# Attention scores of chunks 1 to 3 as three products of high and low parts

**Profile.** How to read it: one execution, slowest core, us unless ns; L and a number is a source line. 1 busy time by engine, 2 the same in 40 slices (tenths; PEclk the granted TensorE clock), 3 DMA queues, 4 the chain that set the end, 5 groups by cost and what they waited for, 6 DMA issues and landing times. The chain is left out here.

```text
span 3484.2 us, 125333 instructions
## 1 busy us (share of the span) xinstructions
PE 3127.2 (90%) x53104; PEld 2329.9 (67%) x53104; DVE 2488.2 (71%) x6333; ACT 1943.7 (56%) x4014; POOL 1248.7 (36%) x980
## 2 busy tenths in 40 slices
PE   3999999999999999799968989999999999967998
PEld 2777777777777776577746666666666666645776
DVE  3776677767676666677657877778777777757775
ACT  1666666666666666566544555555555554525664
POOL 3333333333333333355513233332333323334554
PEclk9999999999999999899989999999999999988999
DMA  2100001000000000233300000000000000002333
GB/s 93 34 28 31 31 30 34 27 31 30 31 30 31 27 27 27 80 110 112 96 27 3 3 18 3 18 3 3 18 3 14 7 3 3 3 1 86 111 113 107
DMA packets 75861, 129.36 MB, mean 37 GB/s; under 512 B 11312, under 2 KB 21040, under 8 KB 74928
## 3 DMA queue, kind: packets, MB, share of 16 engines
q1 hardware_dynamic: 75312, 121.36, 10.9%
HBM read 85.15 MB, written 2.62 MB: 25 GB/s over the span
## 5 line engine op out<-in xcount | busy, mean ns | idle before, releaser
L673 ACT ACTIVATE a_prob<-a_s,a_shift,a_scale 128x128 f32<-128x128 f32 (+3 forms) x512 | 311.7, 613 | 238.0 <-DVE a_shift L759 226.6
L1789 POOL TENSOR_TENSOR ffn_weighed<-ffn_silu,ffn_shares 128x512 f32<-128x512 f32 x256 | 332.9, 1303 | 265.7 <-ACT ffn_silu L1753 244.7
L756 DVE TENSOR_REDUCE a_neg_max<-a_s 128x2 f32<-128x256 f32 (+3 forms) x256 | 209.2, 817 | 301.2 <-PE a_s L575 301.1
L401 POOL TENSOR_TENSOR a_k_sin<-a_k_swap,sin_swap 128x512 f32<-128x512 f32 x64 | 82.4, 1288 | 777.8 <-DMA a_k_swap<-a_k_own 777.8
L978 POOL TENSOR_TENSOR t_rstd<-t_var_eps,minus_half 128x4 f32<-128x4 f32 x96 | 97.7, 1017 | 729.9 <-DVE t_var_eps L1356 729.9
L1276 ACT COPY t_num<-t_n 128x512 f32<-128x512 f32 x96 | 56.2, 585 | 453.5 <-PE t_n L1061 453.0
L1905 DVE TENSOR_TENSOR ffn_ps_u<-ffn_weighed,ffn_ps_u 128x512 f32<-128x512 f32 x256 | 177.5, 694 | 154.1 <-POOL ffn_weighed L1789 152.9
L1426 DVE TENSOR_TENSOR t_mixed<-t_s,upto 128x512 f32<-128x512 f32 x384 | 238.3, 683 | 10.6 <-PE t_s L1037 9.0
L1753 ACT ACTIVATE ffn_silu<-ffn_ps_g 128x512 f32<-128x512 f32 x272 | 163.2, 600 | 129.1 <-PE ffn_ps_g L1643 112.9
L661 ACT COPY a_probT<-a_t 128x128 f32<-128x128 f32 (+3 forms) x512 | 193.9, 433 | 66.1 <-PE a_t L590 62.8
L1738 ACT CAST ffn_h_hi<-ffn_ps_u 128x512 fp32r<-128x512 f32 x272 | 159.3, 586 | 122.6 <-DVE ffn_ps_u L1905 117.7
(11 more groups left out here) (230 smaller groups left out, 8901.2 us busy)
## 6 DMA issues: line engine op xcount, KB each, us to landing
ffn_shares<-ffn_spread SPq DMA_DIRECT2D x256, 256.0 KB, 3.2
a_k_swap<-a_k_own SPq DMA_DIRECT2D x128, 128.0 KB, 2.1
a_y_swap<-a_y_own SPq DMA_DIRECT2D x128, 128.0 KB, 2.0
a_staged<-in_pairs SPq DMA_DIRECT2D x8, 384.0 KB, 3.0
t_next<-in_t_w SPq DMA_DIRECT2D x12, 256.0 KB, 3.1
t_next_rows<-in_t_rows SPq DMA_DIRECT2D x6, 448.0 KB, 4.2
x<-in_x SPq DMA_DIRECT2D x8, 256.0 KB, 5.1
out<-x SPq DMA_DIRECT2D x1, 2048.0 KB, 8.7
```

Source lines behind the costliest of these rows:

```text
L673: nc.scalar.activation(prob[c % 2][h][:, 0:(c + 1) * P], ps[f"s{h}"][:, 0:(c + 1) * P], ACT.Exp, bias=shift[:, k:k + 1], scale=scale[slot. ...
L756: nc.vector.tensor_reduce(neg_max[:, two], ps_s[:, :, 0:(c + 1) * P], AX.X, ALU.max, negate=True).then_inc(s["negs"], 1)
L1789: nc.gpsimd.tensor_tensor(weighed[n % 2][:], silu[n % 2][:], shares[k % RING][:], ALU.mult).then_inc(weighed_done, 1)
```

**Timings so far.**

| | us |
|---|---|
| time, median of 3 runs (3482.96 to 3488.33) | 3484.2 |
| time of the profiled execution | 3485.95 |
| span of the profiled execution | 3484.2 |
| TensorE busy | 3127.2 (90%) |
| VectorE busy | 2488.2 (71%) |
| ScalarE busy | 1943.7 (56%) |
| GpSimd busy | 1248.7 (36%) |
| score products (line 571), first and last start | 77.2 and 1388.3 |

**Computes.**

```python
Qn = _chunked(Q, KK, VK)                    # linear attention, each row divided by a norm
Qr = _rotary(Qn)
Kr = _rotary(K)
scale = 1.0 / jnp.sqrt(jnp.float32(HD))
scores = jnp.einsum('bhqd,bhkd->bhqk', Qr, Kr) * scale      # <- the products that change
scores = jnp.where(mask, scores, -jnp.inf)
attn = jax.nn.softmax(scores, axis=-1)
out = jnp.einsum('bhqk,bhkd->bhqd', attn, V)
```

**Modification.** The rotated keys and the rotated query each get a high part (a rounded copy of type fp32r) and a low part (what is left). GpSimd makes them in step `inc`: the keys' high part ahead of the power, the other three behind it. The scores of chunks 1, 2 and 3 are then high x high + high x low + low x high, summed in the same bank; chunk 0 stays one float32 product. The product of the two low parts is left out.

```diff
--- before.py
+++ after.py
@@ -280,6 +280,8 @@
         shift = sb("shift", [P, U])
         row_sum = sb("row_sum", [P, U])
         inv_sum = sb("inv_sum", [P, U])
+        keys_hi, keys_lo, query_hi, query_lo = ([sb(f"{n}{i}", [P, SEQ], F32R) for i in range(2)]
+                                                for n in ("keys_hi", "keys_lo", "query_hi", "query_lo"))
         prob = [[sb(f"prob{i}_{h}", [P, SEQ]) for h in range(2)] for i in range(2)]
         probT = [sb(f"probT{i}", [P, 2, SEQ]) for i in range(2)]
 
@@ -295,7 +297,7 @@
         emptied = {k: sem("emptied_" + k) for k in plan.BANKS}
 
         EVENTS = dict(xcopy=2, k_swapped=32, k_cosd=1, k_sind=1, keys=1, y_swapped=32, y_parts=2, query=1, zk=1, zk_sums=1,
-                      statec=3, pows=1, n8=1, y_intra=2, scales=1, negs=4, shifts=4, inv=1)
+                      statec=3, pows=1, n8=1, key_parts=2, query_parts=2, y_intra=2, scales=1, negs=4, shifts=4, inv=1)
         PHASE = {n: "mix" if n in ("negs", "shifts") else "out" if n == "inv" else "in" for n in EVENTS}
         s = {n: sem(n) for n in EVENTS}
         w_loaded, state_set = sem("w_loaded"), sem("state_set")
@@ -371,7 +373,7 @@
 
             @block.gpsimd
             def _(pool):
-                begin(pool, "xcopy k_sind keys pows")
+                begin(pool, "xcopy k_sind keys pows key_parts query_parts")
 
                 nc.gpsimd.tensor_copy(mem["xT"][:, B * SEQ:(B + 1) * SEQ], mem["xT"][:, 0:SEQ]).then_inc(wrapped, 1)
                 pool.wait_ge(wrapped, 1)
@@ -404,10 +406,25 @@
                         pool.nop(nofuse=True)
                         nc.gpsimd.tensor_tensor(keys[slot.parity_in][:], k_cos[:], k_sin[:], ALU.add).then_inc(s["keys"], 1)
                     elif step == "inc":
+                        i = slot.parity_in
+                        wait(pool, "keys", slot, 1)
+                        pool.nop(nofuse=True)
+                        nc.gpsimd.tensor_copy(keys_hi[i][:], keys[i][:]).then_inc(s["key_parts"], 1)
                         wait_emptied(pool, "a2", slot, "inc")
                         pool.nop(nofuse=True)
                         nc.gpsimd.tensor_tensor(norm[:], norm2[:], mem["plus_half"][:, 0:U],
                                                 ALU.pow).then_inc(s["pows"], 1)
+                        wait(pool, "key_parts", slot, 1)
+                        pool.nop(nofuse=True)
+                        nc.gpsimd.tensor_tensor(keys_lo[i][:], keys[i][:], keys_hi[i][:].bitcast(F32),
+                                                ALU.subtract).then_inc(s["key_parts"], 1)
+                        wait(pool, "query", slot, 1)
+                        pool.nop(nofuse=True)
+                        nc.gpsimd.tensor_copy(query_hi[i][:], query[i][:]).then_inc(s["query_parts"], 1)
+                        wait(pool, "query_parts", slot, 1)
+                        pool.nop(nofuse=True)
+                        nc.gpsimd.tensor_tensor(query_lo[i][:], query[i][:], query_hi[i][:].bitcast(F32),
+                                                ALU.subtract).then_inc(s["query_parts"], 1)
 
                 pipeline(pool, plan, weights_in, weights_out, body)
 
@@ -567,9 +584,15 @@
                         own = slice(c * P, (c + 1) * P)
                         for h in range(2):
                             free(f"s{h}")
-                        for h in range(2):
-                            nc.tensor.matmul(ps[f"s{h}"][:, 0:(c + 1) * P], query[slot.parity][rows(1 - h), own],
-                                             keys[slot.parity][rows(1 - h), 0:(c + 1) * P], start=True, stop=False)
+                        if c == 1:
+                            pe.wait_ge(s["key_parts"], slot.of("mix") * 2 + 3)
+                            pe.wait_ge(s["query_parts"], slot.of("mix") * 2 + 3)
+                            pe.nop(nofuse=True)
+                        for k, (q, k_) in enumerate(((query, keys),) if c == 0 else
+                                                     ((query_hi, keys_hi), (query_hi, keys_lo), (query_lo, keys_hi))):
+                            for h in range(2):
+                                nc.tensor.matmul(ps[f"s{h}"][:, 0:(c + 1) * P], q[slot.parity][rows(1 - h), own],
+                                                 k_[slot.parity][rows(1 - h), 0:(c + 1) * P], start=k == 0, stop=False)
                         for half in range(2):
                             for h in range(2):
                                 t = nc.tensor.matmul(ps[f"s{h}"][:, c * P + half * HD:(c + 1) * P],
```

**Effect.** Change in run time: +2.7%.

The changed kernel took 3578.7 us (median of 4 runs, 3577.12 to 3579.9) against 3485.4 us before (4 runs, one more than in the table ahead), a ratio of 1.027 (95% interval 1.0253 to 1.0287): 93 us slower.

A forecast was written before the change was run, and what follows sets the result against it. The prediction took TensorE, nearly always busy in 64 attention slots of some 20.5 us, as the bound. Chunks 1 and 2 save 12 to 22 us, taken as 18, with GpSimd's work free: 3466 us, range 3448 to 3486.

The forecast's parts named there:

- has room: GpSimd in the attention stage: waited 472.4 us in 39 slots for the swapped keys, so four added operations fit.
- the scale is wanted some 3 us later: Behind the power: the keys' high part delays the power by a few tenths, but its dependent scale is needed 3 us later.
- the one in danger: VectorE's running sum, beside GpSimd's high part of the keys, could be stretched; TensorE waits for this sum.
- the counter-case: Running sum 0.5 us longer costs 64 x 0.5 = 32 us against 18, giving 3498 us; slower by over 0.2%: 0.14.
- three products of high and low parts take less than the float32 one: TensorE, chunk 3: 0.86 us instead of 1.13 if heads overlap; saving put at 0.15 to 0.27 us with six weight loads.
- the 0.19 to 0.34 foreseen: TensorE's scores of chunks 1 and 2: us saved together per slot, scaled by columns from chunk 3's saving.
- what chunks 1 and 2 save comes off the time: No wait for the sum follows these chunks, so 64 slots give 12 to 22 us, of which 18 was taken.
- The low parts were ready before chunk 1 wanted them: GpSimd's three operations behind the power should be done a microsecond or more before chunk 1 asks for them.
- The wait before the power: GpSimd's 27.7 us of waiting there is filled by the first added operation, which delays the power by a few tenths.
- Chunk 3's gain: TensorE: chunk 3's saving of 0.15 to 0.27 us mostly lengthens the following wait for the running sum.

**Why the prediction was wrong.**

The prediction was 3466 us in a range of 3448 to 3486, with 74% for faster and 14% for slower; 3578.7 us was measured.

**What decided the outcome.** The work added to GpSimd held two tiny operations of VectorE. GpSimd's subtraction for the keys' low part ran beside VectorE's step of the scale, in 63 of 64 slots, and its subtraction for the query's low part beside the shift of chunk 0, in 56 of 64. These two VectorE operations on 8 and on 2 numbers then took some 1.26 and 1.10 us instead of 0.17 and 0.16. The first exponential started 2.0 us later (7.2 us after the start of the matmuls that end the sums, 5.2 us before, medians of some 50 slots), ScalarE's copies of the token projections came behind it, and TensorE lost 1.2 us in a slot waiting for them. The four GpSimd operations alone, with the old products, made the kernel 76 us slower; the same four with three of them moved behind the two small operations made it only 7 us slower; and with the keys' low part alone put back beside the scale's step, that step took 1.25 us again and the kernel another 27 us. So this is shown, and it is 69 of the 93 us.

**The step that failed.** The prediction said that GpSimd "has room" and that the scale is wanted some 3 us later, and so priced the added work by GpSimd's own idle time and by when its results are wanted: the three operations behind the power stand in its sum at nothing. Alone, with the keys' high part, they cost 76 us. The 3 us were misread as well. They hold only from the start of the power, which itself takes 1.96 us; in the kernel before, VectorE lay idle in one slot for 0.54 us between the scale's reciprocal and the maximum of chunk 0, and 0.65 us of delay was what the chain took up when the scale's step alone was held for 1.08 us. The prediction did look for VectorE operations stretched beside GpSimd, but only at the long ones, and named the running sum as the one in danger. The running sum took 1678 ns on average against 1583 ns before, 0.1 us and not the 0.5 us that the counter-case allowed for. It did not ask what VectorE does in the microseconds behind the power, where two operations of 0.17 us stand in the chain to the first exponential. Measured by their own length they are nothing, but an operation can be held for as long as the GpSimd operation beside it lasts, here 1.29 us.

The Trainium skill, page "SBUF — State Buffer", section "Who interferes with whom", says that VectorE and GpSimd share one pair of ports as an exclusive lock held for the whole instruction, that a VectorE instruction with two SBUF inputs contends with a GpSimd instruction that reads SBUF, and that `tensor_scalar` can, under conditions on its operands, while `tensor_reduce` never does. By that rule, the trace agrees: the shift has two SBUF inputs and is held (1.10 us), the scale's step is a `tensor_scalar` and is held (1.26 us), and the maximum, a `tensor_reduce`, keeps its 0.42 us. It does not agree everywhere: three VectorE operations with two SBUF inputs kept their 0.68 to 0.69 us beside GpSimd's power, which reads SBUF too.

**The products.** That three products of high and low parts take less than the float32 one was right, and the two heads do overlap in this format: three pairs of 512 columns took 0.81 us from the first start to the mask, 0.96 us as float32. Chunks 1 and 2 together became 0.19 us shorter (0.54 to 0.46 and 0.75 to 0.64 us), the low end of the 0.19 to 0.34 foreseen; chunk 3 became 0.15 us shorter. The term that failed is that what chunks 1 and 2 save comes off the time, 12 to 22 us, because no wait follows them as it follows chunk 3. With the products alone the kernel took 3488.6 us against 3487.7, no gain: the 0.35 us came back as a longer step ahead of the sums (+0.13 us), ahead of the next projections, which need the low part of x that the running sum pushes back (+0.11 us), ahead of chunk 0 (+0.09 us) and ahead of chunk 3 (+0.07 us). TensorE waits for the running sum in 38 of 39 slots, and what it saves anywhere in the slot can be lost there. Within the change the products even cost 3578.7 - 3563.8 = 15 us, from two kernels that were not timed beside each other. By the slot means 0.34 us of shorter products stand against 0.24 us more before the sums and 0.19 us more ahead of chunk 0, and the whole slot is 0.11 us longer, 64 x 0.11 = 7 us. The other 8 us are not accounted for, and why exactly these waits grow was not isolated. The traces show that with the products the running sum took 1678 ns on average against 1581 without, and that VectorE's first rotation of the query was held beside the keys' high part in 10 of 36 slots against none.

**Right.** The low parts were ready before chunk 1 wanted them, by 2.3 us or more. The wait before the power was mostly filled and the power came about 0.3 us later. Chunk 3's gain was mostly lost in the wait for the sums.

**What to carry to other kernels.**

Before work goes to an idle GpSimd, list what VectorE does in just that stretch, the tiny operations first: one that sits in a chain to another engine can cost the length of the GpSimd instruction, not its own. Place such work where VectorE waits anyhow, or beside operations that keep their time, and look whether its result is still in time; here both could not be had, and with the products the later place, where TensorE had to wait for the parts, was still 69 us slower than the kernel before. Where an engine waits for others in nearly every slot, do not count a saving on it as time before you have looked for such waits all the way round the slot; here 0.35 us in a slot gave nothing.

**What the hardware showed that was not expected.**

An operation of 2 numbers in a row was held for 0.94 us beside a GpSimd subtraction of 512. It is not GpSimd being busy that matters: beside the power (8 numbers, 1.96 us long) VectorE's three operations that rotate the query kept 0.68 to 0.69 us. By the rule of the Trainium skill's page "SBUF — State Buffer", section "Who interferes with whom", they should contend, with two SBUF inputs each beside an operation that reads SBUF; the measurement decides, and here they did not. The first of the three took 1.09 us where the rounding of the keys' high part had started 0.07 us before it, as in this slot of the changed kernel, VectorE's three rows and then GpSimd's two:

```profile
894.98 1.09 DVE L761 TENSOR_TENSOR a_y_cos<-a_y_own,cos 128x512 f32<-128x512 f32 x1
895.99 0.69 DVE L763 TENSOR_TENSOR a_y_sin<-a_y_swap,sin_swap 128x512 f32<-128x512 f32 x1
896.71 0.69 DVE L765 TENSOR_TENSOR a_query<-a_y_cos,a_y_sin 128x512 f32<-128x512 f32 x1
...
894.91 0.61 POOL L412 CAST a_keys_hi<-a_keys 128x512 fp32r<-128x512 f32 x1
895.48 2.09 POOL L415 TENSOR_TENSOR a_norm<-a_norm,plus_half 128x8 f32<-128x8 f32 x1
```

It goes the other way too: with the running sum already under way, GpSimd's rounding took 1.55 us instead of 0.61. The same section of the Trainium skill's "SBUF — State Buffer" says that issue order decides who blocks; the trace agrees, 1.55 us for GpSimd where the sum had started 0.36 us earlier, and 1.26 us for VectorE where the subtraction had started 0.06 us earlier.
